# The causal score triangle of an attention kernel, cut into chunks in another way

### Which function is being tuned?

```python
xn = _layernorm(x, axis=-1)
...
scores = jnp.einsum('bhqd,bhkd->bhqk', q, k) / math.sqrt(Hd)
causal = jnp.triu(jnp.ones((S, S), dtype=bool), k=1)
scores = jnp.where(causal, jnp.finfo(scores.dtype).min, scores)
attn = jax.nn.softmax(scores, axis=-1)
out = jnp.einsum('bhqk,bhkd->bhqd', attn, v)
...
x = x + _L0_attn_ref(xn, ...) + _L0_ffn_ref(xn, ...)   # the second is a top-2-of-8 expert layer
```

### What was edited?

The ten blocks of a head's triangle are put into three chunks in another way: the four diagonal blocks (512 columns, DIAG), two blocks next to the diagonal (256 columns, NEAR) and two pairs of blocks (512 columns, FAR). Before, a chunk was one or two rows of blocks (512, 384 and 256 + 128 columns by key; 256 + 128, 384 and 512 by query). The mask is added to the DIAG chunk alone, for both forms of the scores. The exponentials of a chunk are written at strides into `probs`, where two heads share a row of 2,560 elements, so that each row of blocks lies together for `weigh`. The maxima of the blocks go to `nm` and a second tile `rest`, which are combined by two operations at a group's end. `weigh` takes the rows of blocks in another order.

```diff
-CHUNKS = [[(0, 0, 512)], [(0, 1, 384)], [(0, 2, 256), (256, 3, 128)]]
-CHUNK_AT, CHUNK_W = [0, 512, 896], [512, 384, 384]
-PW = sum(CHUNK_W)
+DIAG, NEAR, FAR = range(3)
+BY_KEY = [[[(P * t, t, t, P) for t in range(TJ)], [(0, 0, 1, P), (P, 2, 3, P)], [(0, 0, 2, 2 * P), (2 * P, 1, 2, 2 * P)]],
+          [[(P * (3 - t), t, t, P) for t in range(TJ)], [(0, 2, 3, P), (P, 0, 1, P)], [(0, 1, 2, 2 * P), (2 * P, 0, 2, 2 * P)]]]
+BY_QUERY = [[(P * t, t, t, P) for t in range(TJ)], [(0, 3, 2, P), (P, 1, 0, P)], [(0, 2, 0, 2 * P), (2 * P, 3, 0, 2 * P)]]
+CHUNK_W = [4 * P, 2 * P, 4 * P]
+PW = 5 * S
+TILE_AT = [[640 * t for t in range(TJ)], [2048 - 512 * t for t in range(TJ)]]
...
-    return divmod(PAIRS - 1 - at, 3)
+    return 1 - at // 3, at % 3
+
+def probs_of(room, gp, h, c):
+
+    w = room[:, gp, :]
+    lo, hi, step, at, width = [[(0, 2560, 640, 0, P), (0, 2560, 1280, P, P), (0, 1024, 512, 2 * P, 2 * P)],
+                               [(512, 2560, 512, 0, P), (512, 2560, 1024, 640, P), (1280, 2560, 640, 384, 2 * P)]][h][c]
+    return w[:, lo:hi].rearrange("p (a t) -> p a t", t=step)[:, :, at:at + width]
...
-        probs = [sb(f"probs{p}", [P, G, PW]) for p in range(2)]
+        probs = [sb(f"probs{p}", [P, G // 2, PW]) for p in range(2)]
...
-                at, w = CHUNK_AT[c], CHUNK_W[c]
                 for h in range(2):
                     n = ring(("T", i, pair, h), b)
                     act.wait_ge(st_full, n + 1)
-                    nc.scalar.activation(probs[i % 2][:, 2 * gp + h, at:at + w], st[:, n % ST_BANKS, 0:w],
-                                         ACT.Exp, scale=SCALE).then_inc(st_free, 1)
+                    dst = probs_of(probs[i % 2], gp, h, c)
+                    src = st[:, n % ST_BANKS, 0:CHUNK_W[c]].rearrange("p (a t) -> p a t", a=dst.shape[1])
+                    nc.scalar.activation(dst, src, ACT.Exp, scale=SCALE).then_inc(st_free, 1)
...
-                if c == 0:
-                    dst, src = part[i % 2][:, g, :], wk[:, w, :, 0:3 * P].rearrange("p h (u k) -> p h u k", u=3)
-                else:
-                    dst, src = nm[i % 2][:, g, c + 1], wk[:, w, :, 0:(c + 2) * P]
+                room, col, wide = [(nm, 0, P), (rest, 0, P), (rest, 2, 2 * P)][c]
+                count = CHUNK_W[c] // wide
+                dst = room[i % 2][:, g, col:col + count]
+                src = wk[:, w, :, 0:CHUNK_W[c]].rearrange("p h (u k) -> p h u k", u=count)
...
-                    nc.vector.tensor_copy(nm[i % 2][:, :, 0], part[i % 2][:, :, 0]).then_inc(nm_done, 1)
-                    nc.vector.tensor_tensor(nm[i % 2][:, :, 1], part[i % 2][:, :, 1], part[i % 2][:, :, 2],
-                                            ALU.min).then_inc(nm_done, 1)
+                    m, r = nm[i % 2], rest[i % 2]
+                    nc.vector.tensor_tensor(m[:, :, 3], m[:, :, 3], r[:, :, 0], ALU.min).then_inc(nm_done, 1)
+                    dve.wait_ge(nm_done, b.at(2 * (NI * b.n + i) + 1, 2 * NI))
+                    nc.vector.tensor_tensor(m[:, :, 1:], m[:, :, 1:], r[:, :, 1:], ALU.min).then_inc(nm_done, 1)
...
-                by_q = ([(P, 1), (0, 0)] if c == 0 else [(0, c + 1)]) if b.n < NB and (key_b or where) else []
-                by_k = CHUNKS[at % 3][::-1] if beside is not None else []
-                for piece in range(2):
-                    if piece < len(by_k):
-                        col, kt, width = by_k[piece]
+                by_q = BY_QUERY[c] if b.n < NB and (key_b or where) else []
+                by_k = BY_KEY[0][c] if beside is not None else []
+                for piece in range(len(BY_QUERY[c])):
+                    first, final = piece == 0, piece == len(BY_QUERY[c]) - 1
+                    if by_k:
                         q, k = stack_q[beside.n % 2], stack_k[beside.n % 2]
                         for h in range(2):
                             r = slice(32 * (2 * (at // 3) + h), 32 * (2 * (at // 3) + h) + 32)
+                            col, kt, qt, width = BY_KEY[h][c][piece]
                             last = nc.tensor.matmul(st[:, (n + h) % ST_BANKS, col:col + width],
-                                                    k[r, i, kt * P:kt * P + P], q[r, i, kt * P:S],
-                                                    start=piece == 0, stop=False, skip_group_check=True)
-                    if piece < len(by_q):
-                        col, j = by_q[piece]
+                                                    k[r, i, kt * P:kt * P + P], q[r, i, qt * P:qt * P + width],
+                                                    start=first, stop=final and c != DIAG, skip_group_check=True)
+                            if final and c != DIAG:
+                                last.then_inc(st_full, 1)
+                    if by_q:
+                        col, j, kt, width = by_q[piece]
                         q, k = stack_q[b.n % 2], stack_k[b.n % 2]
                         for h in range(2):
-                            r, width = slice(32 * (2 * gp + h), 32 * (2 * gp + h) + 32), (j + 1) * P
-                            out = wk[:, w, h, col:col + width]
-                            nc.tensor.matmul(out, q[r, i, j * P:j * P + P], k[r, i, 0:width],
-                                             start=piece == 0, stop=False, skip_group_check=True)
-                if by_k:
+                            r = slice(32 * (2 * gp + h), 32 * (2 * gp + h) + 32)
+                            last = nc.tensor.matmul(wk[:, w, h, col:col + width], q[r, i, j * P:j * P + P],
+                                                    k[r, i, kt * P:kt * P + width],
+                                                    start=first, stop=final and c != DIAG, skip_group_check=True)
+                        if final and c != DIAG:
+                            last.then_inc(wk_full[w], 1)
+                if by_k and c == DIAG:
                     for h in range(2):
-                        room = st[:, (n + h) % ST_BANKS, :]
-                        if at % 3 < 2:
-                            diag, mask = room[:, 0:P], maskt[:, 0, :]
-                        else:
-                            diag, mask = room.rearrange("p (a t) -> p a t", a=2)[:, :, 0:P], maskt[:, :, :]
-                        nc.tensor.matmul(diag, identb[:, :], mask, start=False, stop=True,
-                                         skip_group_check=True).then_inc(st_full, 1)
-                if by_q:
+                        nc.tensor.matmul(st[:, (n + h) % ST_BANKS, :], identb[:, :], maskt[:, :, :].rearrange("p a t -> p (a t)"),
+                                         start=False, stop=True, skip_group_check=True).then_inc(st_full, 1)
+                if by_q and c == DIAG:
                     for h in range(2):
-                        if c == 0:
-                            diag, mask = wk[:, w, h, :].rearrange("p (a t) -> p a t", a=2)[:, :, 0:P], maskb[:, 3:5, :]
-                        else:
-
-                            diag, mask = wk[:, w, h, P:(c + 2) * P], maskb[:, 3 - c:4, :]
-                        last = nc.tensor.matmul(diag, identb[:, :], mask, start=False, stop=True, skip_group_check=True)
+                        last = nc.tensor.matmul(wk[:, w, h, :], identb[:, :], maskb[:, :, :].rearrange("p a t -> p (a t)"),
+                                                start=False, stop=True, skip_group_check=True)
...
-                pe.wait_ge(st_free, ring(("T", i, 3 + min(tiles[-1], 2), 1), b) + 1)
-                if 0 in tiles:
+                pe.wait_ge(st_free, ring(("T", i, 4 if tiles[0] == 2 else 5, 1), b) + 1)
+                if 2 in tiles:
                     if i == 0:
                         pe.wait_ge(v_ready, b.at(b.n + 1, 1))
                     wait(pe, o_evac, b.at(NI * b.n + i, NI))
-                for c in range(3):
-                    for at, kt, w in CHUNKS[c]:
-                        if kt in tiles:
-                            for g in range(G):
-                                o = CHUNK_AT[c] + at
-                                last = nc.tensor.matmul(po[32 * g:32 * g + 32, kt * P:S], v32[b.n % 2][:, kt, 4 * i + g, :],
-                                                        probs[i % 2][:, g, o:o + w], start=kt == 0, stop=kt == TJ - 1,
-                                                        skip_group_check=True)
-                if TJ - 1 in tiles:
+                for kt in tiles:
+                    for g in range(G):
+                        o = TILE_AT[g % 2][kt]
+                        last = nc.tensor.matmul(po[32 * g:32 * g + 32, kt * P:S], v32[b.n % 2][:, kt, 4 * i + g, :],
+                                                probs[i % 2][:, g // 2, o:o + S - kt * P], start=kt == 2, stop=kt == 1,
+                                                skip_group_check=True)
+                if 1 in tiles:
...
-                            weigh(prev, (i - 1) % NI, ((0,), (1,), (2, 3))[pair])
+                            weigh(prev, (i - 1) % NI, ((2, 3), (0,), (1,))[pair])
```

(14 more changed lines are left out.)

### What does the profiler show before the change?

One profiled execution on the slowest core, in us unless ns is written; L12 is line 12 of the kernel. 1 busy time (PEld: TensorE's weight loads), 2 busy tenths in 40 slices (PEclk: granted clock), 3 DMA queues, 4 the chain that ended last, 5 costly groups with the idle time before them and its releaser, 6 DMA issues.

```text
span 624.6 us, 13527 instructions
## 1 busy us (share of the span) xinstructions
PE 526.3 (84%) x4516; PEld 328.4 (53%) x4516; DVE 434.0 (69%) x863; ACT 328.1 (53%) x829; POOL 211.6 (34%) x221
## 2 busy tenths in 40 slices
PE   2658669899989989974999999999978888888893
PEld 1324224444444454454999999996434344444342
DVE  8988886877877867851666666665788887886222
ACT  1402015657656656652666666666654654665670
POOL 5293053855745735200000000000453543433432
PEclk9957557999999999996999999999999999999897
DMA  7175400241231231572222222220013113201115
GB/s 214 33 221 169 119 6 7 60 116 51 65 98 55 66 100 45 176 237 72 66 66 68 65 66 67 67 64 28 19 48 97 53 33 97 69 21 30 32 30 151
DMA packets 57794, 49.13 MB, mean 79 GB/s; under 512 B 8464, under 2 KB 46864, under 8 KB 57616
## 3 DMA queue, kind: packets, MB, share of 16 engines
q1 hardware_dynamic: 50272, 34.10, 20.0%
q0 software_dynamic: 4096, 8.40, 4.5%
q10 hardware_dynamic: 3376, 5.97, 2.9%
HBM read 17.51 MB, written 16.25 MB: 54 GB/s over the span
## 4 chain that ended last, share of the span: by engine, by line
PE 63%; DVE 18%; ACT 5%; issue 5%; DMA 4%; SPq 2%; DVEq 1%; POOL 1%; POOLq 0%; ACTq 0%
PE po L1115 11%; PE st L1073 10%; PE st L1253 10%; PE st L1091 7%; DVE nm L804 6%; PE wk L1100 6%; PE po L1262 5%; PE st L1262 4%; PE st L1135 4%; ACT probs L658 3%; PE wk L1082 2%; DMA m_dram<-mrow 2%; DVE part L804 1%; SPq L391 1%; DVE xn_room L751 1%
## 5 line engine op out<-in xcount | busy, mean ns | idle before, releaser
L658 ACT ACTIVATE probs<-st 128x384 f32<-128x384 f32 (+1 forms) x384 | 180.9, 523 | 141.1 <-PE st L1091 141.0
L804 DVE TENSOR_REDUCE nm<-wk 128x2 f32<-128x1024 f32 (+1 forms) x97 | 108.6, 1131 | 25.3 <-PE wk L1100 24.4
L1073 PE MATMUL st<-stack 32*128 32x512 f32 (+3 forms) x512 | 93.3, 399 | 31.2 <-ACT probs L658 19.0
L1082 PE MATMUL wk<-stack 32*128 32x512 f32 (+3 forms) x512 | 95.5, 411 | 20.1 <-DVE nm L804 14.8
L698 ACT ACTIVATE scratch<-st,scratch 128x128 f32<-128x128 f32 x288 | 82.1, 368 | 47.2 <-PE st L1253 47.2
L509 POOL TENSOR_TENSOR scratch<-scratch,rope_sb 128x512 f32<-128x512 f32 x14 | 17.7, 1264 | 252.5 <-ACT scratch L597 252.4
L1073 PEld LDWEIGHTS st<-stack 32*128 32x128 f32 x512 | 44.8, 185 | 97.4 <-ACT probs L658 54.1
L566 POOL DMA_INDIRECT yg<-y_dram,place x64 | 61.4, 959 | 84.0 <-DVE acc L1003 72.4
L1115 PE MATMUL po<-probs,v 128*32 128x512 f32 (+3 forms) x1024 | 89.5, 446 | 0.0
L1100 PE MATMUL wk<-maskb,identb 128*128 128x256 bf16 (+1 forms) x384 | 87.1, 311 | 0.0
L1253 PE MATMUL st<-scratch 128*128 128x128 f32 x576 | 80.6, 284 | 2.2 <-DVE scratch L966 1.6
(11 more groups left out here) (115 smaller groups left out, 662.1 us busy)
## 6 DMA issues: line engine op xcount, KB each, us to landing
stack<-halves SPq DMA_DIRECT2D x64, 128.0 KB, 2.6
xg_dram<-probs SPq DMA_DIRECT2D x12, 384.0 KB, 4.6
xg<-xg_dram SPq DMA_DIRECT2D x72, 64.0 KB, 1.8
y_dram<-scratch SPq DMA_DIRECT2D x72, 64.0 KB, 1.6
stack<-halves SPq DMA_DIRECT2D x64, 64.0 KB, 2.1
xn_room<-in_w_dram ACTq DMA_DIRECT2D x1, 2064.0 KB, 8.6
acc<-in_x_dram SPq DMA_DIRECT2D x8, 256.0 KB, 5.3
stack<-zeros SPq DMA_DIRECT2D x32, 64.0 KB, 2.1
```

The source lines that it names most:

```text
L658: nc.scalar.activation(probs[i % 2][:, 2 * gp + h, at:at + w], st[:, n % ST_BANKS, 0:w], ACT.Exp, scale=SCALE).then_inc(st_free, 1)
L804: nc.vector.tensor_reduce(dst, src, AX.X, ALU.max, negate=True).then_inc(wk_free[w], 1)
L1073: last = nc.tensor.matmul(st[:, (n + h) % ST_BANKS, col:col + width], k[r, i, kt * P:kt * P + P], q[r, i, kt * P:S], start=piece == 0, sto ...
L1082: nc.tensor.matmul(out, q[r, i, j * P:j * P + P], k[r, i, 0:width], start=piece == 0, stop=False, skip_group_check=True)
```

### What were the times without the change?

| | |
|---|---|
| time, median of 3 (range) | 634.17 us (628.2 to 640.24) |
| the profiled execution's own time | 626.42 us |
| its span | 624.6 us |
| TensorE busy (matmuls) | 526.3 us, 84% |
| VectorE busy | 434.0 us, 69% |
| ScalarE busy | 328.1 us, 53% |
| GpSimd busy | 211.6 us, 34% |
| chain that ended last | TensorE 63%, VectorE 18%, ScalarE 5%, issue 5% |

### What did the forecast say?

TensorE was taken to set the pace in attention, sharing it with the exponentials. Savings of 0.35 and 0.16 us less 0.20 us give 0.31 us per half group, 17 us over 56; forecast 616 us, range 599 to 633.

### Faster or slower?

Change in run time: +1.9%.

The changed kernel takes 639.85 us (median of 4 runs, 638.3 to 640.17), the kernel before 631.18 us (median of 4, 625.51 to 640.24); the ratio is 1.0189, 95% interval 1.0139 to 1.024, so it is slower; whether by more than 2% is open. The ratio leaves out slower runs of the kernel before; in later runs of it times of 633.75 to 639.38 us came with a mean granted clock of TensorE of 0.905 to 0.915.

The account below looks back on a forecast made before the run.

Parts of the forecast that it names:

- The cost on TensorE: Masks and products of a half group on TensorE: 0.35 and 0.16 us less, scores 0.20 us more, net 0.31 us less.
- The scores of the three chunks: Score products on TensorE per half group: 0.59 + 0.37 + 0.49 us after, 1.25 us before, so 0.20 us more.
- The strongest way to no gain: Small products' weights cannot load ahead: each further product costs 0.15 us, not 0.05; half group 0.19 us longer, kernel 645 us.
- The step that failed: In the attention stretches, 0.31 us less per half group shortens a path that TensorE ends; 56 half groups give 17 us.
- NEAR and FAR reach ScalarE without a mask: In steps that wait for exponentials, no mask stands in front of these chunks, which shortens the steps; no size given.
- VectorE as what may take the gain back: VectorE, busy 37.7 of 50 us with little slack, may take back the shortening of steps waiting for exponentials; no size given.

### Why was the prediction wrong?

The main cause of the slowdown is TensorE's clock. The change took work from TensorE without shortening the path by nearly as much, so the array stood idle more often, and its granted clock fell to half in batches 4, 5 and 7. Between 450 and 600 us the mean clock was 0.93, 0.90 and 0.97 in three stretches of 50 us; it was 1.00, 1.00 and 0.97 before. Batches 4 and 5 grew from 96.8 to 104.4 us; of the 11.9 us by which the traced execution grew 7.6 lie there and 3.1 in batch 7 and the end. With products that compute nothing of use put into the idle places of TensorE the clock stayed at 1.00 there, the two batches took 97.3 us, and the kernel 627.01 us against 640.04 us for the changed kernel on the same chip. The kernel before took 627.85 us on that chip, so with the clock kept up the changed kernel is level with it (ratio 1.002, 0.9982 to 1.0058). Runs of both kernels with a mean clock of 0.905 took 638 to 641 us alike. The Trainium skill's page "TensorE: Matmul & The Clock Gate" (Part 1: The HAM clock gate) says that the array runs at half rate unless recent activity releases it. The traces agree as far as they go, with a recorded clock of 1.0 or 0.5 only and falls behind idle places: a 1.80 us wait for VectorE in batch 5, and waits of at most 0.78 us for ScalarE in batch 7. How much idle time a fall takes is not shown.

Point by point (a half group is three of the six steps of a group; `st` holds the scores by key, `wk` those by query):

- The cost on TensorE was forecast well. The prediction put the gain at 0.31 us for each half group; it was 0.39 (2.77 to 2.38 us). The scores of the three chunks were put at 0.59 (DIAG, the four blocks on the diagonal), 0.37 (NEAR, two blocks) and 0.49 us (FAR, two pairs of blocks) and took 0.60, 0.38 and 0.43. The strongest way to no gain, that further small products on the same rows cost far more than 0.05 us beside their columns, did not come: DIAG's last three started 0.11 us apart, columns included. The same page of the Trainium skill (LDWEIGHTS (loading the stationary operand)) says that a weight load is timed by its columns and that 32 rows take as long as 128; the trace agrees roughly, with 0.18 us for these loads and 0.14 to 0.19 us for f32 loads of 128 rows. An estimate by that formula of the Trainium skill is 107 ns for 128 columns. That is close to the spacing of 0.11 us at full clock, but the loads last longer and overlap, and at half clock the products start 0.21 us apart; so it is not shown that the load sets the spacing.
- The step that failed is that the 0.31 us lie "on a path that TensorE ends; 56 half groups give 17 us". A batch at full clock became 0.67 us shorter (45.71 to 45.04), not 2.5 (8 times 0.31); in seven batches that is an estimate of 5 us instead of 17. The chain of waits counts most of its time on TensorE, but in steps 3 to 5 that time alternates with exponentials: a step begins when the first exponential of the step before has ended, and ScalarE begins when the scores and the mask of `st` are done. The `wk` masks, from which most of the gain came, stand behind that point. Three useless products, 0.82 us in all, put between step 5 and the next step 0 did not lengthen the link between the first exponentials of these two steps at all: 1.94 us with and without them.
- The prediction said that NEAR and FAR reach ScalarE without a mask and shorten the steps that wait for exponentials. It left out that DIAG does the opposite. It puts four products in a row and a mask of 512 columns ahead of its first exponential; the link from step 5 to step 0 grew from 1.51 to 1.94 us. With only the scores by key cut in the new way this link was 1.93 us, a batch took 47.48 us, and the kernel 648.14 us. With only the scores by query cut in the new way the link was 1.67 us, and a batch 45.18.
- Steps 0 and 1, which do carry the products with the values, did gain (2.06 to 1.94 and 1.70 to 1.44 us). Step 2 did not (1.71 both times): there ScalarE is probably the limit now, with two exponentials of 512 columns (1.08 us) and the readout of the outputs (0.60 us) back to back; no run tested this.
- The prediction named VectorE as what may take the gain back. It has a part in it. TensorE's waits behind the four additions of expert results grew from some 1.5 to 1.8 us, and with the clock kept at 1.00 batches 4 and 5 still took 97.3 us, no less than the 96.8 before. These waits are also some of the idle time in which the clock falls: with only the waits for ScalarE filled some 7 us at half clock were left in batches 4 and 5, with these filled too none. With the scores by query alone cut anew they were 1.8 us and the clock fell; with the scores by key alone 1.2 us, and it did not in the traced run. The longer stretch by itself was not the main cause: the four additions take 2.74 us (2.53 before) with the added products too, in the kernel that took 627.01 us.
- That the clock could answer to a smaller load was in no term and no rival of the prediction.

What is left over lies before batch 1, which began at 140.0 us instead of 137.0; in a second trace of the changed kernel it began at 141.5. In the first 100 us the mean clock was 0.77 and 0.53 in two stretches of 50 us, where the kernel before had 0.80 and 0.56. With either half of the change alone batch 1 was as late (140.2 by query, 140.7 by key). No products were added there, and the cause of this part stays open.

### What carries over to other kernels?

Time saved on the busiest engine counts only where its instruction is what the next one waits for; here the masks saved stood behind the signal to ScalarE, and the chunk that took them all put more ahead of it. Where two engines hand work to and fro, add up each link (first product, mask, first exponential) before and after instead of the busy time. And when work is taken from TensorE without a shorter path, look at the granted clock of each stretch: here the idle array cost more than the work that was saved, and useless products in its waits were a quick test of that.

### What did the runs show of the hardware?

- The time of one and the same program follows the mean granted clock of its run: 19 runs of the kernel before on one chip go from 623.63 us at 0.936 to 639.38 us at 0.905. The spread of 2.5% between runs thus went with the clock.
- At half clock successive products of 128 columns on the same rows start 0.21 us apart (0.11 at full clock), and a pair of masks of 512 columns takes 1.06 us (0.59).
- Up to five useless products a group, and six more in three steps, made the changed kernel 2% faster (640.04 to 627.01 us) with TensorE at 2.4 GHz from 450 to 600 us. In the kernel before, up to five a group narrowed the range of its runs from 623.63 to 639.38 us to 623.92 to 628.99.
- TensorE's clock fell to half three times between 590 and 614 us of the changed kernel, though none of the waits shortly ahead was longer than 0.78 us.
